# Attention: VectorE instead of ScalarE copies a group's products out of PSUM

## The chip, the cores and the metric

One core of one Trainium2 chip runs the whole program. The metric is the device time of one execution in microseconds. Five engines work side by side, each through its own instruction list in order, and meet at semaphores: TensorE (PE, matmuls; PEld is its weight load), VectorE (DVE), ScalarE (ACT), GpSimd (POOL) and SyncE (SP, which issues DMAs).

## The reference

The program computes one transformer block over 4096 tokens of width 512: a layer norm, causal attention with 16 heads of width 32 with rotary embedding, and a gated MLP with ternary weights, both added to the input. The change is in the attention alone:

```
scores = jnp.einsum('bhqd,bhkd->bhqk', q, k) / norm
scores = jnp.where(causal, scores, mask_value)
attn = jax.nn.softmax(scores, axis=-1)
out = jnp.einsum('bhqk,bhkd->bhqd', attn, v)
```

## The kernel before

Three stages follow each other: `project`, `mlp` and `attend`. In `attend` the queries of a head lie in 8 groups of 512. A *quad* is one group of queries against one block of 512 keys, so group g has g + 1 quads, the last of which is the diagonal one. A head has 36 quads, the run 576. The groups of a head come in the order 7, 6, 1, 0, 5, 2, 4, 3, so the diagonal quads are numbers 7, 14, 16, 17, 23, 26, 31 and 35 of a head.

The loop of every engine runs over the quads n. In iteration n TensorE issues, in turns, four score matmuls of quad n + 1 (`st`, L1192, on a diagonal quad each followed by a mask matmul, L1195) and four maxima products of a quad 16 ahead (`mx`, L1173). Then, unless quad n is diagonal, come the eight matmuls that multiply the probabilities of quad n with the values (`pv`, L1208). All quads of a group but the diagonal one add up in the one PSUM bank `pv`. Three or four iterations behind a diagonal quad, `fold_group` (L1220 to L1244) folds the copied sum with the diagonal quad's own products, and an iteration later `turn_group` (L1252, L1253) turns the result.

Both `st` and `mx` have three banks. A score matmul waits until ACT has taken the exponential of the block three earlier (`exps`, L1322, `p_ready`), and a maxima product waits until VectorE has taken the maximum of the chunk three earlier (`max_chunk`, L1367, or L1371 with a mask on a diagonal chunk; `mx_read`). VectorE also takes the maxima of a group together (L1381), and for one group per fold it forms the reciprocal, the ratio and the sum of `add_output` (L1392, L1395, L1401), one behind each of the first three maxima of an iteration.

`copy_products` (L1331) moves the bank `pv` to `ot` in SBUF. It belongs to the iteration of the diagonal quad, which issues no `pv` matmuls itself; the next iteration's `pv` matmuls, the first of the new group, wait for it (`o_copied`), and so does the fold. ACT runs it between the second and the third exponential of quad n + 1. Group 0 has no such copy, so there are 7 in a head and 112 in all. On POOL the exponentials of pooled quads are added up (`acc`, L1439).

The order of each engine's list is written out by hand in these loops; no planner moves anything.

Of the kernel before, what the change touches and what calls it, by code (L numbers as in the profile page):

```python
# [24 lines left out]
ACT = mybir.ActivationFunctionType  # L25
# [935 lines left out]
def attend(nc, K, S, out):  # L961
# [10 lines left out]
    GROUPS = 4  # L972
# [9 lines left out]
    quads = [(h, k, g, q) for h in range(HEADS) for k, g in enumerate(ORDER) for q in range(g + 1)]  # L982
# [5 lines left out]
    def diagonal(n):  # L988

        return quads[n][3] == quads[n][2]  # L990

    def pooled(n):

        _, _, g, q = quads[n]
        return q < (g - 1 if g in SUMMED else g)

    values_by = [0]
# [9 lines left out]
    def freed(n):  # L1007

        kk = NG * quads[n][0] + quads[n][1]
        return 0 if pooled(n) else kk + 1  # L1010

    def coming(n):

        return [p for p in range(AHEAD + TPG * n, AHEAD + TPG * (n + 1)) if p < len(chunks)]
# [20 lines left out]
    def group(n):  # L1035

        return NG * quads[n][0] + quads[n][1]
# [6 lines left out]
    for n in sorted(ended, reverse=True):  # L1044
        kk = ended[n]
# [4 lines left out]
    with K["scope"], ctx:  # L1050
# [12 lines left out]
        ot = [sb(f"ot{b}", [P, G], F32) for b in range(GROUPS)]  # L1063
# [8 lines left out]
        pv = ps("pv", [P, G], F32)  # L1072
# [13 lines left out]
        pv_done = sem("pv_done")  # L1086
        sum_done = sem("sum_done")
        o_copied = sem("o_copied")
        fold_done = sem("fold_done")
# [9 lines left out]
        def width(n, j):  # L1099

            return slice(j * P if diagonal(n) else 0, G)
# [59 lines left out]
        def _(pe):  # L1161

            def max_chunk(p):

                h, _, g, t, kc = chunks[p]
                b = h % 2
                q = slice(g * G + t * P, g * G + (t + 1) * P)
                w = (t + 1) * P if kc == g else G
                if p % MAXES == 0:
                    pe.wait_ge(qk_loaded[b], LOADS * (1 + h // 2))  # L1170
                if p >= BANKS:
                    pe.wait_ge(mx_read, p - BANKS + 1)
                pe.matmul(mx[p % BANKS][:, 0:w], qst[b][0:ROWS, q], kst[b][0:ROWS, kc * G:kc * G + w],  # L1173
                          start=True, stop=True).then_inc(mx_ready, 1)
# [124 lines left out]
        @block.scalar  # L1299
        def _(act):  # L1300

            def lines_of(kk):

                b = kk % GROUPS
                act.wait_ge(nmt_ready, kk + 1)
                if kk >= GROUPS:
                    act.wait_ge(row_loaded[b], DMA * (kk // GROUPS))
                act.activation(lines[b][:, :], misc[0:MROWS * TPG, 0:P], ACT.Copy).then_inc(line_ready, 1)

            def exps(n, blocks):  # L1310

                old = n - RING
                for j in blocks:
                    act.wait_ge(st_ready, TPG * n + j + 1)
                    if j == 0 and old >= 0:
                        if freed(old) > 0:
                            act.wait_ge(fold_done, freed(old))
                        else:
                            act.wait_ge(pv_done, values_by[old + 1])
                            act.wait_ge(sum_done, adds_by[old + 1])  # L1320
                    w = width(n, j)
                    act.activation(pt[n % RING][:, j, w], st[(TPG * n + j) % BANKS][:, w], ACT.Exp,  # L1322
                                   scale=SCALE).then_inc(p_ready, 1)

            def copy_products(n):

                kk = group(n)
                act.wait_ge(pv_done, values_by[n + 1])
                if kk >= GROUPS:
                    act.wait_ge(fold_done, kk - GROUPS + 1)  # L1330
                act.activation(ot[kk % GROUPS][:, :], pv[:, :], ACT.Copy).then_inc(o_copied, 1)  # L1331

            def unload_fold(n):

                kk = group(n)
                act.wait_ge(fold_done, kk + 1)
                if kk >= 1:
                    act.wait_ge(turn_done, kk)
                act.activation(folds[:, :], misc[:, 0:2 * P], ACT.Copy).then_inc(folded_ready, 1)

            for kk in range(ahead_groups):
                lines_of(kk)
            exps(0, range(TPG))
            for n in range(RUN):
                if n + 1 < RUN:
                    exps(n + 1, range(0, 2))
                if n in turn_in:
                    unload_fold(turn_in[n])
                if n >= 1 and diagonal(n) and quads[n][2] > 0:
                    copy_products(n - 1)  # L1350
                if n + 1 < RUN:
                    exps(n + 1, range(2, TPG))
                if n in rows_at:
                    lines_of(rows_at[n])
            for n in tail:
                unload_fold(n)

        @block.vector
        def _(dve):

            def max_chunk(p):

                _, k, g, t, kc = chunks[p]
                w = (t + 1) * P if kc == g else G
                dve.wait_ge(mx_ready, p + 1)
                if kc < g:
                    dve.reduce_max(pmax[k % 2][:, t, kc:kc + 1], mx[p % BANKS][:, :], axis=AX.X).then_inc(mx_read, 1)  # L1367
                else:
                    if p >= 2:
                        dve.wait_ge(mx_read, p - 1)  # L1370
                    dve.tensor_tensor_reduce(masked[t][:, 0:w], mx[p % BANKS][:, 0:w], mask_q[:, G - w:G],  # L1371
                                             1.0, MASKED, ALU.add, ALU.max, pmax[k % 2][:, t, kc:kc + 1]).then_inc(mx_read, 1)

            def group_max(p):

                kk = ends[p]
                g = ORDER[kk % NG]
                dve.wait_ge(mx_read, p + 1)
                if kk >= GROUPS:
                    dve.wait_ge(nm_ready, kk - GROUPS + 1)  # L1380
                dve.tensor_reduce(gmax[kk % GROUPS][:, :], pmax[kk % 2][:, :, 0:g + 1], axis=AX.X, op=ALU.max,  # L1381
                                  negate=True).then_inc(gmax_ready, 1)

            def add_output(n, step):

                h, k, g, _ = quads[n]
                kk = group(n)
                per_head = lambda ap: ap.rearrange("p (t d) -> p t d", d=HD)
                y = yh[h % 2][:, TPG * g:TPG * (g + 1), :]
                if step == 0:  # L1390
                    dve.wait_ge(turn_done, kk + 1)
                    dve.reciprocal(rec[:, :], totals).then_inc(rec_ready, 1)  # L1392
                elif step == 1:
                    dve.wait_ge(rec_ready, kk + 1)
                    dve.tensor_tensor(per_head(products), per_head(products), rec[:, :].unsqueeze(2).broadcast_to([P, TPG, HD]),  # L1395
                                      ALU.mult).then_inc(ratio_ready, 1)
                else:
                    if k == 0:
                        dve.wait_ge(y_loaded[h % 2], DMA * (h // 2 + 1))
                    dve.wait_ge(ratio_ready, kk + 1)  # L1400
                    dve.tensor_tensor(y, per_head(products), y, ALU.add).then_inc(fold_read, 1)  # L1401
                    if k == NG - 1:
                        dve.wait_ge(fold_read, kk + 1)
                        dve.sem_inc(out_ready, 1)

            dve.wait_ge(mask_set, 2)
            for p in range(AHEAD):
                max_chunk(p)
                if p - 1 in ends:
                    group_max(p - 1)  # L1410
            for n in range(RUN):
                ahead = coming(n)
                for j in range(TPG):
                    if j < len(ahead):
                        max_chunk(ahead[j])
                        if ahead[j] - 1 in ends:
                            group_max(ahead[j] - 1)
                    if j < 3 and n - 1 in turn_in:
                        add_output(turn_in[n - 1], j)
                if not ahead and len(chunks) - 1 in coming(n - 1):  # L1420
                    group_max(len(chunks) - 1)
            for n in tail:
                for step in range(3):
                    add_output(n, step)
# [99 lines left out]
```

## Time and profile before

| | us |
|---|---|
| median of 3 runs (lowest, highest) | 3116.77 (3116.28, 3116.85) |
| the profiled execution, whole | 3116.35 |
| its span from first to last instruction | 3114.6 |
| busy in it: PE, DVE, ACT, POOL | 3018.3, 1990.9, 1684.0, 1923.2 |
| granted TensorE clock, mean share | 0.984 |

The attention stage begins near 1103 us and takes the remaining two thirds. A timeline row gives the start in us from the span's start, the length in us, the engine, the line, the operation, what it writes and reads, and the idle time ahead of it with what ended that. A row with "x4" holds four instructions in one, and its length runs from the first one's start to the last one's end. Matmul ends are modelled, so for TensorE the distance from start to start says more than the busy time.

### The profile page before, as it was taken

The numbers are of one execution on the slowest core, as the hardware profiler recorded it, in microseconds if no ns is written. First come the engines' busy times: TensorE is split into PE (matmuls) and PEld (weight loads), VectorE is DVE, ScalarE is ACT, GpSimd is POOL, SyncE is SP. The second block draws the span as 40 slices with busy tenths as digits, with TensorE's granted clock in tenths as the row PEclk, the third lists the DMA queues.
The fourth block names the chain that finished last, engine by engine and source line by source line (L and its number), as shares of the span: only waits on it lengthen the run. The fifth ranks groups of instructions, "written<-read, shape, count | busy, mean of one in ns | idle before, by whom it ended". The sixth has DMA issues, their size and how long they took to land.

```text
span 3114.6 us, 60714 instructions
## 1 busy us (share of the span) xinstructions
PE 3018.3 (97%) x22651; PEld 2060.0 (66%) x22672; DVE 1990.9 (64%) x4370; ACT 1684.0 (54%) x3501; POOL 1923.2 (62%) x1179
## 2 busy tenths in 40 slices
PE   7999699999999989999999999999999999999998
PEld 5676588888888846666666666666666666666654
DVE  7999733333333377767777777777777777777771
ACT  5666433333333326656666666666666566666665
POOL 0000022222222238989889889889898898898897
PEclk9999899999999969999999999999999999999999
DMA  6787551111111322213223123132132231331300
GB/s 246 271 297 285 215 203 51 27 54 54 54 54 42 49 41 39 49 22 52 40 36 48 33 38 54 28 44 47 25 49 42 36 48 29 41 53 25 46 11 15
DMA packets 255775, 225.34 MB, mean 72 GB/s; under 512 B 210171, under 2 KB 211195, under 8 KB 246300
## 3 DMA queue, kind: packets, MB, share of 16 engines
q1 hardware_dynamic: 255516, 221.90, 29.3%
q8 instruction: 161, 2.64, 0.4%
q14 instruction: 98, 0.80, 0.1%
HBM read 133.24 MB, written 88.08 MB: 71 GB/s over the span
## 4 chain that ended last, share of the span: by engine, by line
PE 60%; ACT 2%; DVE 1%; POOL 1%; issue 1%; POOLq 0%
PE st L1192 19%; PE mx L1173 16%; PE pv L1208 14%; PE misc L1231 3%; PE misc L1237 2%; ACT p L1322 1%; PE misc L1227 1%; PE st L1195 1%; PE misc L1220 1%; POOL acc L1439 1%; DVE pmax L1367 1%; PE misc L1244 1%; PE misc L1252 1%; PE misc L1253 0%; PE misc L1179 0%
## 5 line engine op out<-in xcount | busy, mean ns | idle before, releaser
L1322 ACT ACTIVATE p<-st 128x512 f32<-128x512 f32 (+3 forms) x2304 | 1143.6, 577 | 736.3 <-PE st L1192 562.0
L1367 DVE TENSOR_REDUCE pmax<-mx 128x1 f32<-128x512 f32 x1792 | 1155.6, 683 | 512.7 <-PE mx L1173 505.2
L1439 POOL TENSOR_TENSOR acc<-acc,p 128x1024 f32<-128x1024 f32 x544 | 1294.9, 2380 | 55.8 <-POOL acc L1439 25.1
L1192 PE MATMUL st<-cols 98*128 98x512 f32 (+3 forms) x2304 | 930.9, 411 | 7.2 <-ACT p L1322 6.5
L1173 PE MATMUL mx<-cols 96*128 96x512 f32 (+3 forms) x2304 | 921.0, 404 | 7.3 <-PEq L755 6.8
L1192 PEld LDWEIGHTS st<-cols 98*128 98x128 f32 x2304 | 436.2, 190 | 434.3 <-ACT p L1322 270.4
L1173 PEld LDWEIGHTS mx<-cols 96*128 96x128 f32 x2304 | 443.5, 193 | 113.5 <-DVE pmax L1367 42.4
L1208 PE MATMUL pv<-p,vh 128*32 128x512 f32 x3584 | 479.2, 607 | 0.0
L862 PE MATMUL gu<-m_x_hi,cols 128*128 128x512 f32 x1024 | 399.4, 390 | 20.1 <-DMA cols<-w_ternary 20.1
L863 PE MATMUL gu<-m_x_lo,cols 128*128 128x512 f32 x1024 | 399.1, 390 | 0.0
L917 POOL COPY sqa<-sq 128x512 f32<-128x512 f32 x8 | 4.9, 612 | 629.4 <-ACT sq L903 629.4
L920 POOL TENSOR_TENSOR sqa<-sqa,sq 128x512 f32<-128x512 f32 x120 | 156.9, 1308 | 271.2 <-ACT sq L903 271.2
L1439 POOL TENSOR_TENSOR acc<-p 128x1024 f32<-128x1024 f32 x112 | 266.8, 2382 | 38.0 <-ACT p L1322 36.8
L1371 DVE CUSTOM_DVE_ANT_0 masked<-mx,mask_q 128x128 f32<-128x128 f32 (+3 forms) x512 | 246.6, 483 | 40.7 <-PE mx L1173 36.5
L937 DVE TENSOR_TENSOR hf<-sg,gu 128x512 f32<-128x512 f32 x128 | 88.0, 687 | 276.8 <-PE gu L863 235.3
L862 PEld LDWEIGHTS gu<-m_x_hi,cols 128*128 128x128 f32 x1024 | 192.8, 188 | 60.5 <-DMA m_x_lo<-xn_split 20.5
L863 PEld LDWEIGHTS gu<-m_x_lo,cols 128*128 128x128 f32 x1024 | 192.8, 188 | 40.0
L898 ACT ACTIVATE sg<-gu 128x512 f32<-128x512 f32 x128 | 76.6, 598 | 236.2 <-PE gu L863 236.1
L875 PE MATMUL pr<-pr_wt,h_hi 128*128 128x512 f32 x512 | 200.1, 391 | 0.0
L876 PE MATMUL pr<-pr_wt,h_lo 128*128 128x512 f32 x512 | 199.4, 389 | 0.0
L1439 POOL TENSOR_TENSOR acc<-acc 128x512 f32<-128x512 f32 x112 | 143.7, 1283 | 8.8
L1208 PEld LDWEIGHTS pv<-p,vh 128*32 128x32 f32 x3584 | 70.6, 108 | 107.1 <-ACT p L1322 66.4
(126 smaller groups left out, 3501.8 us busy)
## 6 DMA issues: line engine op xcount, KB each, us to landing
cols<-qk_split SPq DMA_DIRECT2D x192, 256.0 KB, 4.6
qk_split<-e_hi SPq DMA_DIRECT2D x64, 256.0 KB, 2.7
qk_split<-e_lo SPq DMA_DIRECT2D x64, 256.0 KB, 3.2
wq<-w_mlp SPq DMA_DIRECT2D x8, 1536.0 KB, 8.2
w_ternary<-wqo SPq DMA_DIRECT2D x16, 768.0 KB, 5.7
xg<-x SPq DMA_DIRECT2D x8, 1024.0 KB, 9.2
v_tokens<-vt SPq DMA_DIRECT2D x32, 256.0 KB, 6.2
xn_split<-x_hi SPq DMA_DIRECT2D x8, 1024.0 KB, 7.2
```

The source lines that it names most:

```text
L862: pe.matmul(out, w, x_hi[:, k, :], start=(k == 0), stop=False)
L863: last = pe.matmul(out, w, x_lo[:, k, :], start=False, stop=(k == KT - 1))
L875: pe.matmul(pr[t % 2][:, :], h_hi[:, j, tok], w, start=(j == 0), stop=False)
L876: last = pe.matmul(pr[t % 2][:, :], h_lo[:, j, tok], w, start=False, stop=(j == HT - 1))
L920: pool.tensor_tensor(sqa[:, :], sqa[:, :], sq[j % 2][:, :], ALU.add).then_inc(sqa_step, 1)
L1173: pe.matmul(mx[p % BANKS][:, 0:w], qst[b][0:ROWS, q], kst[b][0:ROWS, kc * G:kc * G + w], start=True, stop=True).then_inc(mx_ready, 1)
L1192: last = pe.matmul(bank[:, w], kst[b][0:ROWS + MROWS, kb * P:(kb + 1) * P], qst[b][0:ROWS + MROWS, g * G + w.start:(g + 1) * G], start=Tru ...
L1208: last = pe.matmul(pv[j * HD:(j + 1) * HD, :], vh[h % 2][:, TPG * q + j, :], pt[n % RING][:, j, :], start=(q == 0), stop=(q == g - 1), ski ...
L1322: act.activation(pt[n % RING][:, j, w], st[(TPG * n + j) % BANKS][:, w], ACT.Exp, scale=SCALE).then_inc(p_ready, 1)
L1367: dve.reduce_max(pmax[k % 2][:, t, kc:kc + 1], mx[p % BANKS][:, :], axis=AX.X).then_inc(mx_read, 1)
L1371: dve.tensor_tensor_reduce(masked[t][:, 0:w], mx[p % BANKS][:, 0:w], mask_q[:, G - w:G], 1.0, MASKED, ALU.add, ALU.max, pmax[k % 2][:, t, ...
L1439: own.step(pool.tensor_tensor(out, a, b, ALU.add))
```

## The change

`copy_products` leaves ACT's list, where it stood in the iteration of a diagonal quad between the second and the third exponential, and goes into VectorE's, in the same iteration behind the first maximum and ahead of `add_output`'s first step. It keeps its two waits (`pv_done`, `fold_done`) and its semaphore, and is a `tensor_copy` of 128x512 in place of an ACTIVATE Copy.

```
-                act.activation(ot[kk % GROUPS][:, :], pv[:, :], ACT.Copy).then_inc(o_copied, 1)
...
-                if n >= 1 and diagonal(n) and quads[n][2] > 0:
-                    copy_products(n - 1)
...
+            def copy_products(n):
+
+                kk = group(n)
+                dve.wait_ge(pv_done, values_by[n + 1])
+                if kk >= GROUPS:
+                    dve.wait_ge(fold_done, kk - GROUPS + 1)
+                dve.tensor_copy(ot[kk % GROUPS][:, :], pv[:, :]).then_inc(o_copied, 1)
...
                         max_chunk(ahead[j])
                         if ahead[j] - 1 in ends:
                             group_max(ahead[j] - 1)
+                    if j == 0 and n >= 1 and diagonal(n) and quads[n][2] > 0:
+                        copy_products(n - 1)
                     if j < 3 and n - 1 in turn_in:
                         add_output(turn_in[n - 1], j)
```

VectorE's list around the diagonal quad of group 5 (quad 23 of a head): before, the fifth of the five reductions is the first maximum of iteration 23, and the reciprocal, ratio and sum of an earlier group stand between the maxima behind it.

```order
L1367 TENSOR_REDUCE pmax<-mx 128x1 x5
L1392 RECIPROCAL rec<-misc 128x4
L1367 TENSOR_REDUCE pmax<-mx 128x1
L1395 TENSOR_TENSOR misc<-misc,rec 128x128
L1367 TENSOR_REDUCE pmax<-mx 128x1
L1401 TENSOR_TENSOR yh<-misc,yh 128x128
L1371 ISA masked,pmax<-mx,mask_q 128x256
L1371 ISA pmax 128x1
L1367 TENSOR_REDUCE pmax<-mx 128x1 x7
```

Now the same stretch:

```order
L1357 TENSOR_REDUCE pmax<-mx 128x1 x5
L1380 COPY ot<-pv 128x512
L1390 RECIPROCAL rec<-misc 128x4
L1357 TENSOR_REDUCE pmax<-mx 128x1
L1393 TENSOR_TENSOR misc<-misc,rec 128x128
L1357 TENSOR_REDUCE pmax<-mx 128x1
L1399 TENSOR_TENSOR yh<-misc,yh 128x128
L1361 ISA masked,pmax<-mx,mask_q 128x256
L1361 ISA pmax 128x1
L1357 TENSOR_REDUCE pmax<-mx 128x1 x7
```

The copy stands between the first maximum of iteration 23 and the reciprocal; the three other maxima of that iteration and all of the next come behind it. (The lines are ten or two lower, as the edit moves the text.)

ACT's list over the same iterations: before, the copy stands behind the first two exponentials of quad 24.

```order
L1322 ACTIVATE p<-st 128x256
L1322 ACTIVATE p<-st 128x128
L1322 ACTIVATE p<-st 128x512 x2
L1331 ACTIVATE ot<-pv 128x512
L1322 ACTIVATE p<-st 128x512 x6
L1308 ACTIVATE lines<-misc 8x128
```

Now:

```order
L1322 ACTIVATE p<-st 128x256
L1322 ACTIVATE p<-st 128x128
L1322 ACTIVATE p<-st 128x512 x8
L1308 ACTIVATE lines<-misc 8x128
```

The two exponentials, the two behind the copy and the four of quad 25 follow each other without it. TensorE's, POOL's and SyncE's lists are the same as before.

## Rows read from the trace of the kernel before

**Rows 1.** The page, part 1: busy us (share of the span) xinstructions, by engine.

```profile
PE 3018.3 (97%) x22651; PEld 2060.0 (66%) x22672; DVE 1990.9 (64%) x4370; ACT 1684.0 (54%) x3501; POOL 1923.2 (62%) x1179
```

**Rows 2.** Windows, attention stage: us, busy us by engine, PEclk, DMA share, GB/s.

```profile
1170.00:3100.00 1930.00, 1916.61 (x17826) 1192.43 (x17830) 1345.70 (x3202) 1198.99 (x2629) 1721.02 (x1006) 1.00 0.24 38
```

**Rows 3.** Groups of the attention stage: count, busy us, mean ns, idle before.

```profile
L1367 DVE TENSOR_REDUCE pmax<-mx 128x1 f32<-128x512 f32 x1716 | 1108.2, 683 | 498.8 <-PE mx L1173 496.6
...
L1331 ACT ACTIVATE ot<-pv 128x512 f32<-128x512 f32 x110 | 66.5, 605 | 0.0
```

**Rows 4.** Timeline, VectorE, head 5, iterations 23 and 24: start us, length us, instruction.

```profile
1836.24 0.69 DVE L1367 TENSOR_REDUCE pmax<-mx 128x1 f32<-128x512 f32 x1 [0.85 <-PE mx L1173]
...
1836.93 0.66 DVE L1367 TENSOR_REDUCE pmax<-mx 128x1 f32<-128x512 f32 x1
...
1837.71 0.68 DVE L1367 TENSOR_REDUCE pmax<-mx 128x1 f32<-128x512 f32 x1
...
1838.50 0.41 DVE L1371 CUSTOM_DVE_ANT_0 masked<-mx,mask_q 128x256 f32<-128x256 f32 x1
...
1838.84 2.48 DVE L1367 TENSOR_REDUCE pmax<-mx 128x1 f32<-128x512 f32 x4
```

**Rows 5.** Timeline, ACT, the same two iterations.

```profile
1836.00 1.08 ACT L1322 ACTIVATE p<-st 128x512 f32<-128x512 f32 x2 [1.66 <-PE st L1192]
1836.97 0.60 ACT L1331 ACTIVATE ot<-pv 128x512 f32<-128x512 f32 x1
1837.45 3.07 ACT L1322 ACTIVATE p<-st 128x512 f32<-128x512 f32 x6
```

**Rows 6.** Timeline, TensorE matmuls, the same two iterations.

```profile
1836.97 0.40 PE L1192 MATMUL st<-cols 98*128 98x512 f32 x1
1837.21 0.28 PE L1173 MATMUL mx<-cols 96*128 96x256 f32 x1
...
1837.65 0.49 PE L1173 MATMUL mx<-cols 96*128 96x512 f32 x1
1838.12 0.50 PE L1192 MATMUL st<-cols 98*128 98x512 f32 x1
...
1839.58 0.50 PE L1173 MATMUL mx<-cols 96*128 96x512 f32 x1
```

**Rows 7.** Groups by shape, VectorE, projection stage: whole-bank PSUM reads that write SBUF.

```profile
L406 DVE SCALAR_TENSOR_TENSOR er<-pj,bqk,cs 128x512 f32<-128x512 f32 x64 | 47.7, 745 | 8.2 <-PE pj L692 8.1
...
L394 DVE TENSOR_TENSOR x_lo<-tr,x_hi 128x512 fp32r<-128x512 f32 x32 | 21.2, 684 | 4.7 <-ACT x_hi L542 4.7
```

**Rows 8.** Timeline, VectorE, iteration 8 (group 7 to 6), its first maximum.

```profile
1783.73 0.69 DVE L1367 TENSOR_REDUCE pmax<-mx 128x1 f32<-128x512 f32 x1
```

**Rows 9.** Timeline, TensorE, iteration 8, its fourth maxima product.

```profile
1784.52 0.45 PE L1173 MATMUL mx<-cols 96*128 96x512 f32 x1
```

**Rows 10.** Timeline, VectorE, iterations 14 and 15 (group 6 to 1).

```profile
1806.46 1.88 DVE L1367 TENSOR_REDUCE pmax<-mx 128x1 f32<-128x512 f32 x3
```

**Rows 11.** Timeline, TensorE, iteration 15, its fourth maxima product.

```profile
1807.93 0.45 PE L1173 MATMUL mx<-cols 96*128 96x512 f32 x1
```

**Rows 12.** Timeline, VectorE, iteration 16 (group 1 to 0).

```profile
1810.88 1.28 DVE L1367 TENSOR_REDUCE pmax<-mx 128x1 f32<-128x512 f32 x2
```

**Rows 13.** Timeline, TensorE, iteration 17, second and fourth maxima products.

```profile
1812.21 0.50 PE L1173 MATMUL mx<-cols 96*128 96x512 f32 x1
...
1813.26 0.28 PE L1173 MATMUL mx<-cols 96*128 96x256 f32 x1
```

**Rows 14.** Timeline, VectorE, iterations 26 and 27 (group 2 to 4).

```profile
1845.17 2.48 DVE L1367 TENSOR_REDUCE pmax<-mx 128x1 f32<-128x512 f32 x4 [0.81 <-PE mx L1173]
1849.79 1.89 DVE L1367 TENSOR_REDUCE pmax<-mx 128x1 f32<-128x512 f32 x3 [2.13 <-PE mx L1173]
```

**Rows 15.** Timeline, TensorE, head 6, iteration 0: first product, second score.

```profile
1880.19 0.40 PE L1173 MATMUL mx<-cols 96*128 96x512 f32 x1
1880.54 0.50 PE L1192 MATMUL st<-cols 98*128 98x512 f32 x1
```

More of the change, by code:

```diff
@@ L1323, in exps @@
                                    scale=SCALE).then_inc(p_ready, 1)
[L1325 to L1330, printed above, removed]
-                act.activation(ot[kk % GROUPS][:, :], pv[:, :], ACT.Copy).then_inc(o_copied, 1)
             def unload_fold(n):
```

## The prediction

> **What bounds the kernel now.** I read the page's busy shares first. TensorE is busy for 97% of the span, every other engine for 64% or less [rows 1]. The change touches only the attention stage, so I read the window over it next: TensorE 1916.6 of 1930.0 us, VectorE 1345.7, ACT 1199.0, POOL 1721.0, and a granted clock of 1.00 [rows 2]. TensorE bounds the stage, and on average both VectorE (70%) and ACT (62%) have room for a copy. The groups say the same: VectorE idles 498.8 us ahead of its maxima, nearly all of it waiting for TensorE's products, and ACT's copy takes 605 ns [rows 3].
>
> An average hides where the room lies, and a matmul's modelled end hides short stalls. So I went to the timeline of the iterations where the copy sits and read starts against starts. A diagonal quad's iteration has no `pv` matmuls, and TensorE races through it: here the score matmuls and maxima products start some 0.24 us apart (1836.97 to 1837.21) [rows 6], which is a product each 0.47 us, while VectorE needs 0.60 us for each whole-width maximum (four in 2.48 us, one alone 0.69: 1.79 / 3) [rows 4]. For two iterations, the diagonal one and the next up to its `pv` matmuls, both helpers run behind TensorE, and the three-bank rings `mx` and `st` pass that on.
>
> In iterations 23 and 24 of head 5, VectorE idles 0.85 us ahead of the diagonal iteration's first maximum at 1836.24; behind it not one of the rows has idle time, through the first maximum of iteration 24, which begins at 1838.84 [rows 4] and ends 0.69 us later at 1839.53. TensorE's fourth maxima product of iteration 24 needs that very maximum, and starts at 1839.58 [rows 6], 0.05 us after it. So VectorE ends this stretch. ACT stalls TensorE there too: the third exponential of quad 24, behind the copy, begins at 1837.45 and lasts some 0.60 us [rows 5], the second score matmul of iteration 24 comes at 1838.12, 0.47 us after the product ahead of it instead of 0.24 [rows 6]. That stall is then covered, since the end is set by VectorE.
>
> **The change, part by part.** *Out of ACT.* The copy occupies 0.48 us of ACT's list (1836.97 to 1837.45) [rows 5]. Taking it out lets the two exponentials behind it come 0.48 us sooner, so the late score matmul loses its 0.23 us of stall. It counts only where VectorE doesn't end the stretch, which I take place by place.
>
> *Into VectorE.* The copy stands behind the diagonal iteration's first maximum, within the unbroken run. Its price is the distance from its start to the next start. The trace has no VectorE copy of a PSUM bank. The nearest row is `x_lo`, 128x512 read from PSUM and written to SBUF, 684 ns [rows 7], against 683 for a maximum [rows 3], whose distance is 0.60 us. A dearer form of the same size, `er`, takes 745 ns [rows 7], 0.06 more, so 0.66 is the upper end. The lower end is ACT's own distance for this copy, 0.48. I take 0.60, as the `x_lo` row is nearest. The Trainium skill ("VectorE: DVE Perf Modes", the section on the TRN2 errata) gives 120 cycles plus one per element at 0.96 GHz for PSUM to SBUF, which would be an estimate of 658 ns; no run so far shows such a copy, and the sum by it would be the same within the range.
>
> *The waits it takes along.* The copy waits for the `pv` matmuls of the quad before, which were issued ahead of the diagonal iteration's first score. The first maximum, behind which it stands, is of a product issued later than those matmuls, so that wait has ended when the copy comes up; `fold_done` is four groups old. Queued behind the copy are that iteration's other three maxima, the reciprocal, ratio and sum where there are any, and the next iteration's maxima. TensorE waits for all of those maxima within 0.05 us of their end. The next `pv` matmuls need the copied bank only an iteration later, as before. No DMA and no POOL instruction moves.
>
> *The seven places in a head.* Delay of the fourth product behind the diagonal iteration = 0.60 less the slack it has against its maximum plus 0.05:
> - Group 5 to 2, iterations 23 and 24: product 1839.58, maximum ends 1839.53 [rows 4, 6]. Slack 0: +0.60.
> - Group 4 to 3, iterations 31 and 32: the same list on VectorE but for the widths of two masked maxima and their places, an unbroken run again: +0.60.
> - Group 7 to 6: the maximum 1783.73 + 0.69 = 1784.42 [rows 8], the product 1784.52 [rows 9]. Slack 0.05: +0.55.
> - Group 6 to 1: the second of three from 1806.46 ends at 1806.46 + 0.60 + 0.69 = 1807.75 [rows 10], the product 1807.93 [rows 11]. Slack 0.13: +0.47.
> - Group 1 to 0, iterations 16 and 17: the third maximum of iteration 16 ends at 1810.88 + 1.28 = 1812.16 [rows 12] and frees the second product at 1812.21 [rows 13]. Moved to 1812.81, it is followed by two more at 0.47 us each, so the fourth comes at 1813.75 instead of 1813.26 [rows 13]: +0.49.
> - Group 2 to 4, iterations 26 and 27: a fold follows in the same iteration. VectorE's four maxima take 2.48 us from 1845.17, then it idles 2.13 us [rows 14]. The 0.60 goes into that hole: 0. Without the fold it would cost as much as the others.
> - Group 3 to the next head, iterations 35 and 0: VectorE has a masked chunk of 128 and one of 256 columns among its four, and isn't last. Here only ACT's stall is seen: the second score at 1880.54 comes 0.35 us after the product at 1880.19 [rows 15] instead of 0.24, and the two products behind it inherit that. I put the gain at 0.2 us.
>
> Sum of a head: 0.60 + 0.60 + 0.55 + 0.47 + 0.49 + 0 - 0.20 = +2.51 us, times 16 heads = +40 us. TensorE gets no slack for it afterwards: in the `pv` part of iteration 24 VectorE catches up, as it does now, but TensorE's list is full and has nothing to regain. The profiled execution took 3116.35 us (span 3114.6), the median of three is 0.42 above it. 3116.8 + 40 = 3157 us.
>
> The ends: at 0.48 the five stalls are 0.12 less each, 1.91 a head, +31 us, 3147. At 0.66 they are 0.06 more, 2.81 a head, +45 us, 3162.
>
> **The rivals.**
> *The copy is hidden and ACT's stall goes (faster).* The shares speak for it: VectorE idles 498.8 us before its maxima [rows 3]. The mechanism is that the copy fits into idle time between the first and the fifth maximum, and the second score of the next iteration comes 0.1 to 0.23 us sooner, at six places in a head: about 6 x 0.2 x 16 = 19 us, 3098. It decides from the point where VectorE has 0.6 us of idle time between those two maxima; the rows show none at the most frequent form of place [rows 4]. Weak.
> *A half-price copy.* If VectorE took two columns a cycle, the copy would last as a 256-column row, which blocks VectorE for 0.34 us (1838.50 to 1838.84) [rows 4]. Each stall shrinks by 0.26: (0.34 + 0.34 + 0.29 + 0.21 + 0.23 - 0.20) x 16 = +19 us, 3136. Nothing in the trace shows VectorE at such a rate on a 4-byte PSUM operand: maxima, sums and differences all take 683 to 745 ns [rows 3, 7]; but none of them is a plain copy. In the Trainium skill ("VectorE: DVE Perf Modes", The perf-mode tier table) a `tensor_copy` from PSUM is capped at twice the base rate, and the section Why PSUM operands drop a tier says one times for fp32.
> *The delay isn't absorbed anywhere.* If the fold's hole didn't take its 0.60, the slacks were needed for something else and the last place lost too, it would be 7 x 0.60 x 16 = +67 us, 3184. Against it: 2.13 us of idle time [rows 14]. Weak.
> *Nothing moves.* That needs VectorE's delay and ACT's relief to cancel. They would have to be equal at each place, where the rows give 0.5 to 0.6 against 0.1 to 0.23.
>
> **How the numbers follow.** The forecast has 0.72, the half-price copy 0.12, the unabsorbed delay 0.06, the hidden copy 0.05, no change 0.05. Predicted 3157. The range leaves out the hidden copy, no change and the unabsorbed delay, and takes in both ends of the price and the half-price copy: 3134 to 3166, where 4 us above the upper end stand for what the two extra waits cost VectorE. 0.2% (6 us) is about what a measurement of this kernel can tell from no change; slower by more than that has 0.72 + 0.12 + 0.06 = 0.90.
>
> **What would show it.** Right: the copy's row on VectorE near 0.68 us; the fourth product behind a diagonal iteration 0.5 to 0.6 us later against the iteration's first score at the places of [rows 4 to 13], and still 0.05 us after its maximum; no change in iterations 26 and 27; the second score of the next iteration now held by the maxima products ahead of it, not by an exponential; the TensorE clock still 1.00. Wrong: idle time on VectorE behind the copy, a copy well under 0.6 us, or iterations elsewhere in the head that change their length.

## The result, and the profile after

The changed kernel takes 3157.01 us (median of 4 runs, 3156.0 to 3157.87), the kernel before 3116.81 beside it: a ratio of 1.0129, 95% interval 1.0112 to 1.0147. It is slower by 40 us. The profiled execution took 3156.0 us, its span is 3154.2.

The page of the changed kernel, part 1, against [rows 1]:

```profile
PE 3030.5 (96%) x22672; PEld 2058.3 (65%) x22672; DVE 2055.8 (65%) x4482; ACT 1659.8 (53%) x3389; POOL 1921.9 (61%) x1179
```

and the window over the same 1930 us of the attention stage, against [rows 2]:

```profile
1170.00:3100.00 1930.00, 1891.16 (x17494) 1172.95 (x17497) 1405.66 (x3302) 1150.68 (x2462) 1684.96 (x990) 1.00 0.24 38
```

In this stretch of equal length TensorE has fewer instructions behind it (17494 against 17826) and is busy 25 us less; the granted clock is 1.00 as before. TensorE has not got slower work, it waits more. For whom, the groups of the stage show, over 1170 to 3140 us, as the stage is longer now (count, busy us, mean ns, idle us before and what ended it; L1357 is the former L1367, L1380 the copy):

```profile
L1357 DVE TENSOR_REDUCE pmax<-mx 128x1 f32<-128x512 f32 x1716 | 1112.0, 683 | 483.8 <-PE mx L1173 481.5
...
L1173 PE MATMUL mx<-cols 96*128 96x512 f32 (+3 forms) x2206 | 883.9, 401 | 32.0 <-DVE pmax L1357 25.5 <-DVE pmax L1361 3.8
...
L1380 DVE COPY ot<-pv 128x512 f32<-128x512 f32 x111 | 75.6, 681 | 31.7 <-PE pv L1208 31.7
```

The kernel before has for the maxima products, over 1170 to 3100 us:

```profile
L1173 PE MATMUL mx<-cols 96*128 96x512 f32 (+3 forms) x2205 | 870.3, 395 | 0.0
```

They had no TensorE idle time then; now some 29 us of it wait for VectorE's maxima, and what the modelled matmul ends hide comes on top. The copy takes 681 ns on VectorE, where ACT took 605 [rows 3]. VectorE still idles 483.8 us ahead of its maxima, almost as much as before [rows 3]: it has room on average, and none where the copy stands. (The copy's own 31.7 us of idle time are four waits in the last head, the longest 10.2 us, where VectorE has no maxima left to take.)

The timeline of VectorE for iterations 23 and 24 of head 5, the place of [rows 4]:

```profile
1850.95 0.69 DVE L1357 TENSOR_REDUCE pmax<-mx 128x1 f32<-128x512 f32 x1 [0.88 <-PE mx L1173]
1851.55 0.68 DVE L1380 COPY ot<-pv 128x512 f32<-128x512 f32 x1
1852.15 0.17 DVE L1390 RECIPROCAL rec<-misc 128x4 f32<-128x4 f32 x1
1852.24 0.66 DVE L1357 TENSOR_REDUCE pmax<-mx 128x1 f32<-128x512 f32 x1
...
1853.02 0.68 DVE L1357 TENSOR_REDUCE pmax<-mx 128x1 f32<-128x512 f32 x1
...
1853.81 0.41 DVE L1361 CUSTOM_DVE_ANT_0 masked<-mx,mask_q 128x256 f32<-128x256 f32 x1
...
1854.15 2.48 DVE L1357 TENSOR_REDUCE pmax<-mx 128x1 f32<-128x512 f32 x4
```

From the copy's start to the next start are 0.60 us (1851.55 to 1852.15), and from the first maximum of iteration 23 to that of iteration 24 now 3.20 us (1850.95 to 1854.15), where it was 2.60 [rows 4]. No row in between has idle time. ACT over the same time, as in [rows 5]:

```profile
1850.70 2.55 ACT L1322 ACTIVATE p<-st 128x512 f32<-128x512 f32 x5 [1.67 <-PE st L1192]
1853.72 0.60 ACT L1322 ACTIVATE p<-st 128x512 f32<-128x512 f32 x1 [0.46 <-PE st L1192]
```

Five exponentials now follow each other, and then ACT idles 0.46 us for a score matmul: it has the time, and TensorE has no work for it. TensorE's matmuls, as in [rows 6]:

```profile
1852.04 0.39 PE L1192 MATMUL st<-cols 98*128 98x512 f32 x1
1852.96 0.50 PE L1173 MATMUL mx<-cols 96*128 96x512 f32 x1 [0.52 <-DVE pmax L1357]
1853.29 0.39 PE L1192 MATMUL st<-cols 98*128 98x512 f32 x1
...
1854.89 0.49 PE L1173 MATMUL mx<-cols 96*128 96x512 f32 x1
...
1856.42 0.50 PE L1192 MATMUL st<-cols 98*128 98x512 f32 x1
```

The first maxima product of iteration 24 stands idle for 0.52 us, released by VectorE. The fourth one starts at 1854.89, 0.05 us after the end of its maximum (1854.15 + 0.69), and 2.85 us after the iteration's first score matmul, where it was 2.26 (1837.32 to 1839.58). The iteration takes 4.38 us (1852.04 to 1856.42).

### The profile page after: what moved, and what is told of

It is laid out like the page before. It is cut to its first block, busy times and chain, and to the rows that moved or that the text cites. A ratio compares the mean times of both kernels' runs of the same rounds, so it can differ in the third digit from the quotient of the medians.

```text
span 3154.2 us, 60735 instructions
## 1 busy us (share of the span) xinstructions
PE 3030.5 (96%) x22672; PEld 2058.3 (65%) x22672; DVE 2055.8 (65%) x4482; ACT 1659.8 (53%) x3389; POOL 1921.9 (61%) x1179
## 4 chain that ended last, share of the span: by engine, by line
PE 56%; DVE 5%; issue 2%; ACT 1%; POOL 0%; DVEq 0%; POOLq 0%
PE st L1192 16%; PE mx L1173 15%; PE pv L1208 14%; PE misc L1231 3%; DVE pmax L1357 3%; PE misc L1237 2%; DVE ot L1380 1%; PE misc L1227 1%; PE st L1195 1%; PE misc L1220 1%; PE misc L1244 1%; ACT p L1322 1%; PE misc L1252 1%; PE misc L1253 0%; POOL acc L1439 0%
## 5 line engine op out<-in xcount | busy, mean ns | idle before, releaser
L1357 DVE TENSOR_REDUCE pmax<-mx 128x1 f32<-128x512 f32 x1792 | 1159.5, 683 | 497.7 <-PE mx L1173 490.2
L1173 PE MATMUL mx<-cols 96*128 96x512 f32 (+3 forms) x2304 | 934.6, 410 | 39.6 <-DVE pmax L1357 25.9
L1192 PE MATMUL st<-cols 98*128 98x512 f32 (+3 forms) x2304 | 918.9, 405 | 3.6 <-ACT p L1322 3.6
L1227 PE MATMUL misc<-p,vh 128*32 128x128 f32 x2560 | 136.0, 273 | 3.9 <-issue 3.9
```

The costliest lines, as they stand in the source:

```text
L1192: last = pe.matmul(bank[:, w], kst[b][0:ROWS + MROWS, kb * P:(kb + 1) * P], qst[b][0:ROWS + MROWS, g * G + w.start:(g + 1) * G], start=Tru ...
L1227: last = pe.matmul(num[tile, :], vh[h % 2][:, TPG * g + j, :], p[:, j, t * P:(t + 1) * P], start=(g == 0 and j == 0), stop=(j == t), skip_ ...
```

## The experiments

For each kernel the lengths of the iterations come from its trace, as the distance between the first score matmuls of successive iterations. The table has the median over the heads of the difference to the kernel before, in us, for the iterations behind the seven copies; the medians of iterations 26 and 27, and of all others that aren't shown, changed by less than 0.05. The +2.47 of e7 holds a slower clock, as told there; in heads where the clock held it is +1.19.

| behind group | iteration | before | changed | e1 | e2 | e3 | e4 | e9 | e7 | e10 |
|---|---|---|---|---|---|---|---|---|---|---|
| 7 | 8 | 3.47 | +0.60 | 0.00 | 0.00 | +0.59 | +0.32 | +0.92 | +1.19 | 0.00 |
| 6 | 15 | 3.38 | +0.52 | -0.08 | -0.09 | +0.50 | +0.25 | +0.83 | +1.11 | -0.08 |
| 1 | 17 | 4.72 | +0.60 | -0.02 | -0.02 | +0.56 | +0.31 | +0.91 | +1.12 | -0.01 |
| 5 | 24 | 3.79 | +0.60 | 0.00 | 0.00 | +0.59 | +0.33 | +0.92 | +1.19 | -0.26 |
| 4 | 32 | 3.78 | +0.60 | 0.00 | 0.00 | +0.59 | +0.33 | +0.92 | +2.47 | -0.26 |
| 3 | 0 | 3.32 | -0.19 | -0.32 | -0.33 | +0.01 | 0.00 | +0.13 | +0.40 | -0.31 |

The kernel before took 3117.91 us beside e1 to e4, 3116.34 beside e5 to e8, and 3117.47 beside e9 and e10.

**e1_ahead.** The same copy, one position earlier.

```
                 ahead = coming(n)
+                if n >= 1 and diagonal(n) and quads[n][2] > 0:
+                    copy_products(n - 1)
                 for j in range(TPG):
...
-                    if j == 0 and n >= 1 and diagonal(n) and quads[n][2] > 0:
-                        copy_products(n - 1)
```

> The same copy on VectorE, but ahead of the diagonal iteration's first maximum, where VectorE idled 0.85 us, in place of behind it. Theory (what counts is the copy's 0.60 us inside the unbroken run of VectorE between that first maximum and the next iteration's first): the copy falls into the idle time and costs nothing; what is left is ACT's relief where VectorE had slack, 0.05 + 0.13 + 0.13 + 0.2 us a head, some 8 us: 3108 us (3104 to 3114), faster than the kernel before. Rival (a copy of that bank by VectorE is dear in itself, wherever it stands: contention, its waits, the later semaphore): 3140 to 3157.

Measured: 3109.45 us, a ratio of 0.9972 (0.9961 to 0.9983). VectorE's timeline at the same place, iterations 23 and 24 of head 5:

```profile
1834.48 0.69 DVE L1380 COPY ot<-pv 128x512 f32<-128x512 f32 x1 [0.24 <-PE pv L1208]
1835.11 0.69 DVE L1357 TENSOR_REDUCE pmax<-mx 128x1 f32<-128x512 f32 x1
...
1837.72 2.48 DVE L1357 TENSOR_REDUCE pmax<-mx 128x1 f32<-128x512 f32 x4
```

The copy ends its wait for the `pv` matmuls after 0.24 us of idle time and is over when the first maximum is due; from that maximum to the one of the next iteration it is 2.61 us again (1835.11 to 1837.72). One position in the list is worth some 48 us. The rival, a copy that is dear by itself, is out.

**e2_none.** No copy on either engine; the `ot` tiles are zeroed once, so the fold adds zeros in place of the groups' sums, and TensorE no longer waits for a copy.

```
-                if q == 0 and copied_by[group(n)] > 0:
-                    pe.wait_ge(o_copied, copied_by[group(n)])
...
+            for o in ot:
+                dve.memset(o[:, :], 0.0).then_inc(o_copied, 1)
...
-                    if j == 0 and n >= 1 and diagonal(n) and quads[n][2] > 0:
-                        copy_products(n - 1)
```

> Leaves out the copy on both engines (the fold reads tiles that are set to zero once), so this is ACT's relief alone. Theory: within 3 us of the kernel with the copy ahead of the first maximum, 3108 us (3104 to 3112). Rival (ACT's copy is what holds the two iterations up, 0.23 us and more at six places): below 3098.

Measured: 3108.65 us, 0.9972 (0.9961 to 0.9983). No copy at all is no faster than the copy ahead of the first maximum, beyond the spread of the runs (e1: 3106.75 to 3110.43). So ACT's relief is worth 8 to 9 us in all: some 5 in iteration 0 (15 times 0.33), 1.4 in iteration 15 and, in e2, 2.7 in iterations 24 and 32 of the last head. And a VectorE copy in the right place costs nothing that these runs can tell.

**e3_idle_work** and **e4_idle_half.** The copy stays on ACT; VectorE gets an idle reduction out of SBUF where the change puts the copy, of 512 columns (e3) or 256 (e4).

```
+                    if j == 0 and n >= 1 and diagonal(n) and quads[n][2] > 0:
+                        dve.reduce_max(spare[:, n:n + 1], mask_q[:, 0:512], axis=AX.X)
                     if j < 3 and n - 1 in turn_in:
```

> The kernel before with its copy on ACT, and on VectorE, behind the first maximum of the same iterations, an idle reduction of 128x512 out of SBUF whose result nobody reads. Theory (occupancy alone): 0.60 + 0.60 + 0.55 + 0.47 + 0.49 us a head and no relief of ACT, 2.71 x 16 = 43 us: 3160 us (3154 to 3165). Rival (the price is the PSUM read or the copy's waits): 3117 to 3130.

> The same with an idle reduction of 256 columns, 0.34 us of VectorE's list. Theory: 0.34 + 0.34 + 0.29 + 0.21 + 0.23 = 1.41 us a head, 23 us: 3139 us (3134 to 3144). Rival (a fixed cost of a disturbance in the iteration, whatever its length): as much as the whole-width one, near 3160.

Measured: e3 3162.12 us, 1.0141 (1.0126 to 1.0157); e4 3141.52 us, 1.0077 (1.0061 to 1.0092). VectorE's timeline of e3 at the same place (lines are one or two higher in this kernel):

```profile
1853.36 0.69 DVE L1368 TENSOR_REDUCE pmax<-mx 128x1 f32<-128x512 f32 x1 [0.85 <-PE mx L1174]
1853.97 0.68 DVE L1420 TENSOR_REDUCE spare<-mask_q 128x1 f32<-128x512 f32 x1
1854.56 0.17 DVE L1393 RECIPROCAL rec<-misc 128x4 f32<-128x4 f32 x1
...
1856.56 2.48 DVE L1368 TENSOR_REDUCE pmax<-mx 128x1 f32<-128x512 f32 x4
```

From maximum to maximum it is again 3.20 us (1853.36 to 1856.56). An instruction that touches neither PSUM nor any semaphore of the copy costs, place by place, what the copy costs to within 0.04 us, and half of it somewhat over half. That settles that the price is VectorE's time in the unbroken run. In e3 iteration 0 is unchanged, so the -0.19 of the changed kernel there is ACT's.

**e5_next.** The copy goes past the maximum on which the fourth product waits, to behind the first maximum of the iteration after.

```
-                    if j == 0 and n >= 1 and diagonal(n) and quads[n][2] > 0:
-                        copy_products(n - 1)
+                    if j == 0 and n >= 2 and diagonal(n - 1) and quads[n - 1][2] > 0:
+                        copy_products(n - 2)
```

> The copy on VectorE, behind the first maximum of the iteration after the diagonal one, so it is just past the maximum for which the fourth product waits. Theory: the unbroken run up to that maximum is as short as before, and only the new group's first value matmuls can wait for the copied bank: it ends some 0.05 to 0.1 us later than they come now, at four places, against 0.2 us of relief at the last one; 3118 us (3112 to 3128). Rival (VectorE's total work in the two iterations counts, not its place): 3150 or more, as with the change.

Measured: 3123.51 us, 1.0022 (1.0013 to 1.0031). The rival is out, but the size was low: iterations 8, 15, 24 and 32 are longer by 0.23, 0.17, 0.15 and 0.15 us, not by 0.05 to 0.1. In iteration 24 of head 5 the fourth product comes 2.27 us after the first score, as before the change (2.26), and the `pv` matmuls, which wait for the bank, at 2.95 instead of 2.80: they start 0.14 us behind the copy's end. So behind the run the copy is cheap but not free, as the `pv` matmuls are then the next to wait for it.

**e6_places.** VectorE copies only behind the groups 2 and 3, ACT behind the other five.

```
+                    if j == 0 and n >= 1 and diagonal(n) and quads[n][1] in (5, 7):
+                        copy_products(n - 1)
```

> VectorE makes the copy only at two of the seven places of a head (group 2 to 4, where a fold follows in the same iteration, and group 3 to the next head), as in the change; ACT makes it at the five others, as before. Theory: 0 and -0.2 us a head, 3 us less than before: 3114 us (3111 to 3117). Rival (each copy costs the same wherever it is): 2/7 of the change's 40 us, 3128.

Measured: 3114.77 us, 0.9993 (0.9984 to 1.0002). The two places of the change that cost nothing are named rightly: iteration 0 is 0.19 us shorter, iterations 26 and 27 are as long as before. The whole is too small to be told from no change by its time; the rival's 3128 is out.

**e7_double** and **e9_half_more.** The changed kernel with an idle reduction of 512 (e7) or 256 columns (e9) behind each copy.

```
                         copy_products(n - 1)
+                        dve.reduce_max(spare[:, n:n + 1], mask_q[:, 0:512], axis=AX.X)
```

> The changed kernel with an idle reduction of 128x512 behind each of its copies, so twice the occupancy at the same place. Theory: at the five places another 0.60 us each, 48 us; at the last place the second one is no longer covered, some 0.4 to 0.6 us, 6 to 10 us more; the hole behind the fold still takes both. 3157 + 55 = 3212 us (3203 to 3220). Rival (the first 0.6 us is a one-off loss of overlap, the rest hidden): below 3185.

Measured: 3247.02 us, 1.0421 (1.0405 to 1.0437), 35 us above the sum and outside my range. The table shows that the places behaved: +1.19, +1.11, +1.12, +1.19 and +0.40 us. What was added is the clock. TensorE's matmuls in iterations 23 and 24 of head 5 (lines are one higher in this kernel):

```profile
1892.10 0.39 PE L1193 MATMUL st<-cols 98*128 98x512 f32 x1
1893.61 0.50 PE L1174 MATMUL mx<-cols 96*128 96x512 f32 x1 [1.12 <-DVE pmax L1358]
1893.94 0.40 PE L1193 MATMUL st<-cols 98*128 98x512 f32 x1
...
1894.74 0.63 PE L1193 MATMUL st<-cols 98*128 98x512 f32 x1
1895.17 0.63 PE L1174 MATMUL mx<-cols 96*128 96x512 f32 x1
1895.59 0.63 PE L1193 MATMUL st<-cols 98*128 98x512 f32 x1
...
1896.79 1.70 PE L1209 MATMUL pv<-p,vh 128*32 128x512 f32 x8
```

and the windows ahead of, at and behind that stall (us, busy us by engine, granted clock, DMA share, GB/s):

```profile
1884.00:1891.00 7.00, 6.74 (x76) 4.27 (x76) 4.11 (x10) 2.88 (x8) 6.69 (x3) 1.00 0.07 12
1891.00:1894.70 3.70, 2.53 (x10) 1.55 (x9) 3.70 (x9) 2.64 (x6) 3.09 (x2) 1.00 0.00 0
1894.70:1898.10 3.40, 3.40 (x14) 1.23 (x12) 2.67 (x6) 1.74 (x4) 3.14 (x3) 0.50 0.00 0
```

TensorE stands idle for 1.12 us until VectorE's maximum, runs a few matmuls, and then the granted clock is 0.50, the lower of its two levels (1.2 GHz), for 3.4 us. In it score and product follow each other at 0.42 us (1895.17 to 1895.59) where the full clock has 0.24, and the eight `pv` matmuls take 1.70 us where they take 1.06. From 1170 us on the clock's records have 26 such stretches in this kernel, seven that begin in iteration 15, seven in iteration 24, eleven in iteration 32 and one in iteration 8, and none in the changed kernel ahead of its last 10 us. Only the seven in iteration 24 follow a stall of over 1 us; the other 19 follow one of 0.84 to 0.94 us. The 35 us over 26 stretches are 1.3 us each; iteration 24 of head 5 took 2.53 us more than before, against 1.19 in heads where the clock held.

> The changed kernel with an idle reduction of 256 columns (0.34 us) behind each copy, between the changed kernel and the one with a whole-width reduction, which took 35 us more than the sum and whose trace shows 26 stretches of 3.4 us at a granted clock of 0.50. Theory (the sum stays linear as long as the clock holds, and it fell there where TensorE stood still for over 1 us in one piece): 5 x 0.34 and some 0.15 at the last place, 1.85 x 16 = 30 us: 3187 us (3182 to 3192) with few stretches at 0.50. Rival (stalls cost more the longer they are for another reason than the clock): 3195 or more at a full clock.

Measured: 3197.72 us, 1.0255 (1.0239 to 1.0271). That is 6 us above my range. The places at a full clock are 1.90 us a head above the changed kernel's (0.32, 0.31, 0.31, 0.32, 0.32, 0.32), which gives the 3187 of the sum; the other 10 us go with seven stretches at 0.50, 1.5 us each, where I had expected few. The rival, longer stalls that cost more at a full clock, is out. So the sum is linear at the full clock, and the rest is again the clock's, which fell seven times even here. That also answers my reading that it falls where TensorE stands still for over 1 us in one piece: three of the seven follow a stall of 0.85 us in iteration 24, four a stall of 0.57 us in iteration 32, and in the other heads the same stalls left the clock at 1.00. The length of one stall doesn't decide it; what does, these runs don't show.

**e8_add_later** and **e10_rec_early**, for a faster kernel. On top of e1, at the two places where `add_output` stands in the unbroken run: e8 moves its sum to behind the first maximum of the next iteration, e10 also its reciprocal to ahead of the copy. The edit of e10 (e8 lacks its first two lines and leaves out step 2 alone):

```
+                if n >= 1 and diagonal(n) and n - 1 in turn_in:
+                    add_output(turn_in[n - 1], 0)
                 if n >= 1 and diagonal(n) and quads[n][2] > 0:
                     copy_products(n - 1)
...
+                    if j == 0 and diagonal(n - 1) and n - 2 in turn_in:
+                        add_output(turn_in[n - 2], 2)
-                    if j < 3 and n - 1 in turn_in:
+                    if j < 3 and n - 1 in turn_in and not (j in (0, 2) and diagonal(n)):
                         add_output(turn_in[n - 1], j)
```

> The kernel with the copy ahead of the first maximum, and on top of it the third step of add_output (the sum, 0.20 us of VectorE's list) taken out of the unbroken run at the two places that have it there (group 5 to 2, group 4 to 3), to behind the first maximum of the next iteration. Theory: what leaves the run comes back one for one, 0.20 x 2 x 16 = 6 us: 3103 us (3100 to 3107). Rival (ACT's exponentials or TensorE itself end these stretches as soon as the copy is out): no change, 3109.

> The kernel with the sum moved out of the run (3103.6 us), and the reciprocal too (0.09 us of VectorE's list), to ahead of the copy, into VectorE's idle time before the diagonal iteration's first maximum. Theory: 0.09 x 2 x 16 = 3 us: 3101 us (3099 to 3103). Rival (ACT or TensorE now end these two stretches, or the copy's start is pushed over the edge of the idle time): 3103.6 or more.

Measured: e8 3103.63 us, 0.9958 (0.9944 to 0.9972); e10 3100.65 us, 0.9946 (0.9933 to 0.9960). What leaves the run comes back: iterations 24 and 32 are shorter by 0.19 us in e8 (0.20 expected) and by 0.26 in e10 (0.29 expected). e10 beats both kernels, by 17 us and by 56.

## Why the prediction held, and which terms were off

*What bounds the stretch.* It said that VectorE's unbroken run from the diagonal iteration's first maximum to the next iteration's first sets the fourth product, while the stage's shares leave VectorE room. The rows after show the run at 3.20 us instead of 2.60 and the product still 0.05 us behind; the second score of iteration 24 now follows the product that waited (1852.96 to 1853.29) and no exponential. e1, with the copy ahead of the run, loses the whole cost; e5, with the copy behind it, all but 7 us; and e3 gives it back without a copy.

*The price.* Taken as 0.60 us from the nearest row (`x_lo`, 684 ns), measured 0.60 from start to start and 681 ns long. The half-price copy is out. The Trainium skill ("VectorE: DVE Perf Modes", Why PSUM operands drop a tier) has fp32 out of PSUM at the base rate; by this copy's 681 ns, a maximum's 683, the trace agrees. By the cycle table of the same page of the Trainium skill (the section on the TRN2 errata) the copy would be an estimate of 658 ns; the measured 681 decides.

*The places.* Predicted +0.60, +0.60, +0.55, +0.47, +0.49, 0 and -0.20; measured +0.60, +0.60, +0.60, +0.52, +0.60, 0 and -0.19. Three were taken 0.05 to 0.11 too small, for two reasons. Behind groups 7 and 6 the fourth product itself came as forecast, 0.56 and 0.46 us later against the iteration's first score (1.98 to 2.54 and 2.01 to 2.47, medians over the heads), so the slack was there. But the instruction behind it then came 0.34 and 0.43 us after it instead of 0.29 and 0.38: a product that has just waited passes on 0.05 us more, and the sum had no term for that. Behind group 1 the second product was late by the forecast 0.60, but the two behind it were reckoned at 0.47 each, 0.94 together, while the rows that the forecast stands on have 1.05 (1812.21 to 1813.26 [rows 13]) and the changed kernel 1.06: the 0.11 us of catching up were never there. Together that is 0.21 us a head, 3 us in all.

*What the sum left out.* It multiplied by 16 heads. The last place has a next head only 15 times. And the maxima run 16 quads ahead, so the last 16 iterations have none, and VectorE can't be late for them. In the last head iterations 24 and 32 got shorter, by 1.58 and 1.14 us, instead of longer by 0.60: 3.9 us less. These two misses cancelled by luck, which is why 3157 was met so closely; the sum of all differences in the two traces is 38.7 us. Part of those gains is again the clock. The kernel before, a TensorE row of iteration 24 and two windows in these iterations (us, busy us by engine, granted clock, DMA share, GB/s):

```profile
3064.66 1.59 PE L1192 MATMUL st<-cols 98*128 98x512 f32 x3 [0.48 <-ACT p L1322]
...
3065.90:3069.30 3.40, 3.40 (x13) 1.15 (x12) 0.00 (x0) 1.30 (x5) 3.22 (x2) 0.50 0.00 1
3093.20:3096.60 3.40, 3.40 (x12) 1.12 (x4) 0.00 (x0) 1.91 (x5) 3.22 (x2) 0.50 0.00 0
```

and the changed kernel over its own iterations 24 and 32 of the last head:

```profile
3102.00:3110.00 8.00, 7.39 (x38) 3.31 (x36) 1.37 (x4) 5.82 (x15) 6.52 (x5) 1.00 0.00 0
...
3125.00:3135.00 10.00, 9.17 (x75) 4.52 (x67) 1.37 (x4) 6.44 (x15) 7.44 (x5) 1.00 0.08 14
```

Before, the clock was at 0.50 in both; after, it is 1.00 throughout. There ACT alone feeds TensorE, and its copy stood in the way. The other runs split the two parts. In e3 and e6 ACT still copies at these places: iteration 32 kept its full clock and was 0.65 us shorter than before by that alone, so of its 1.14 us some 0.5 are ACT's. Iteration 24 can't be split so well: the clock fell there in e1, e3, e4 and e6 too, and it was 0.18 to 0.51 us shorter with or without ACT's copy, against 1.58 where the clock held. Why it held in one run and not in another is not shown.

*ACT's relief.* Predicted to be covered at five places and seen at the last; e2 shows it by itself: 0.33 us in iteration 0, 0.09 and 0.02 at two more, nothing at the rest outside the last head. The prediction's hidden-copy rival had put it at 0.1 to 0.23 us at six places, 19 us; it is 8 to 9 us even with the copy gone.

## What to carry to other kernels

An engine with a third of its time idle can still be the last one in a stretch. Before moving work to it, find the run without idle time that ends just before the bounding engine's wait: inside it each instruction costs its start-to-start distance, less what slack the place has, and one position ahead of it the copy cost nothing here. One position behind it, it cost 0.15 to 0.23 us at four places, as the next wait of TensorE was for the copy itself. The same copy made this kernel 40 us slower behind a maximum and 8 us faster ahead of it.

## What was not expected of the hardware

In the changed kernel TensorE stalls of 0.3 to 0.5 us for VectorE, nearly 80 times over, left its granted clock alone. With stalls of 0.6 to 0.9 us (e9) it went to 0.50 for 3.4 us seven times, and with stalls of 0.8 to 1.1 us (e7) 26 times, at 1.3 to 1.5 us each, so that doubling the extra VectorE work (0.60 to 1.20 us) raised the loss from 40 to 131 us. But a short stall is no warrant: in the last head of the kernel before, where TensorE has no maxima products between its score matmuls, the clock fell 1.2 us after a stall of 0.48 us (the row at 3064.66, the window from 3065.90).
